# One-hot matrices of the x1 loop built by one VectorE instruction per tile, with the weight as a second scalar

### What does this kernel compute?

```python
def _L1_gnn_ref(feat, src, dst, iw, ow, ...):          # N = 6250 nodes, H = 256
    h = (feat - mean) * jax.lax.rsqrt(var + EPS) * gamma + beta
    feat_in = h @ W_in + b_in
    feat_out = h @ W_out + b_out
    a_in = jax.ops.segment_sum(feat_in[src] * iw[:, None], dst, num_segments=N)
    a_out = jax.ops.segment_sum(feat_out[dst] * ow[:, None], src, num_segments=N)
    xi = jnp.concatenate((a_in, a_out), axis=1) @ W_x2i + b_x2i
    hh = h @ W_h2h
    ...                                                # sigmoid gate, tanh, mix
x = _layernorm(x + _L0_gnn_ref(...))                   # this is x1
x = _layernorm(x + _L1_gnn_ref(x, ...))
```

### Which lines change?

In the loop over x1 VectorE builds each weighted one-hot of the sum by destination with one instruction, (iota is_equal location) times weight, with both scalars taken per lane, straight into `onehot_w`; ScalarE no longer takes part, and its semaphore goes. A group takes four such instructions in place of one of 512 columns, and they stand behind the wait on `sums` that stood behind the one-hot before. The one-hots of the sum by source are built by four instructions of 128 columns with one scalar per lane instead of one of 512 columns with two tensors.

```diff
-            def weigh(i, r):                        # ScalarE
-                act.wait_ge(s_flags1, R * i + r + 1)
-                act.wait_ge(k["sums"], R * i + r + R - 1)
-                for u in range(U):
-                    w = srt[:, bass.ds(UT * i + U * r + u, 1), WIN]
-                    ins = nc.scalar.activation(onehot_w[:, r % 2, u, :], onehot[:, r % 2, u, :], ACT.Copy, scale=w)
-                ins.then_inc(k["scaled"], 1)
...
             def in_round(i, parts, following):
                 for r in range(R):
-                    weigh(i, r)
                     if r < parts:
                         take_part(3 * (i - PART0) + r, r)
...
             def in_group(i, r, blocks):             # VectorE
-                t = bass.ds(UT * i + U * r, U)
-                dve.wait_ge(k1["scaled"], R * i + r + 1)
-                V.tensor_tensor(onehot[:, r % 2, :, :], srt[:, t, SLOC:SLOC + 1].to_broadcast([P, U, P]),
-                                iota_row[:, :].unsqueeze(1).to_broadcast([P, U, P]), ALU.is_equal
-                                ).then_inc(s_flags1, 1)
                 dve.wait_ge(k1["sums"], R * i + r + R - 1)
+                for u in range(U):
+                    one = bass.ds(UT * i + U * r + u, 1)
+                    loc, w = (srt[:, one, n:n + 1].rearrange("p t o -> p (t o)") for n in (SLOC, WIN))
+                    ins = V.tensor_scalar(onehot_w[:, r % 2, u, :], iota_row[:, :], loc, w, ALU.is_equal, ALU.mult)
+                ins.then_inc(k1["scaled"], 1)
                 for n in range(2):
                     add1(blocks[2 * r + n], 2 * r + n, LAG + 2 * R * i + 2 * r + n)
...
                 loc = out_ring[n % 3].rearrange("p (u f) -> p u f", f=XR)[:, :, XD:XR]
-                V.tensor_tensor(hot_out[:, n % 2, :, :], loc.to_broadcast([P, U, P]),
-                                iota_row[:, :].unsqueeze(1).to_broadcast([P, U, P]), ALU.is_equal
-                                ).then_inc(qs["hot"], 1)
+                for u in range(U):
+                    ins = V.tensor_scalar(hot_out[:, n % 2, u, :], iota_row[:, :], loc[:, u, :], None, ALU.is_equal)
+                ins.then_inc(qs["hot"], 1)
```

More of the change, by code:

```diff
@@ L261, in build @@
         s_vec, s_ready = sem("s_vec"), sem("s_ready")
-        s_flags1 = sem("s_flags1")
         pt = {n: sem(f"s_part_{n}") for n in ("sum", "turns", "copied", "gates", "made")}
@@ L666, in _ @@
             nc.scalar.copy(bn_t, ps[0][:, :]).then_inc(s_bn_t, 1)
-            k = loops["in"]
-            def weigh(i, r):
-                act.wait_ge(s_flags1, R * i + r + 1)
-                act.wait_ge(k["sums"], R * i + r + R - 1)
-                for u in range(U):
-                    w = srt[:, bass.ds(UT * i + U * r + u, 1), WIN]
-                    ins = nc.scalar.activation(onehot_w[:, r % 2, u, :], onehot[:, r % 2, u, :], ACT.Copy, scale=w)
-                ins.then_inc(k["scaled"], 1)
             def take_sum(b, c):
@@ L695, in in_round @@
                         take_sum(3 * (i - PART0 + 1) + r - 1, r - 1)
-            with act.Fori(0, PART0) as i:
-                in_round(i, 0, 0)
             act.wait_ge(qs["added"], 2 * LAG + PAIRS)
@@ L704, in _ @@
             in_round(PART0 + NB // 3, 1, 0)
-            with act.Fori(PART0 + NB // 3 + 1, ROUNDS) as i:
-                in_round(i, 0, 0)
             def copy_turned(b):
```

### Where does the old version spend its time?

The page is one execution under the profiler, slowest core; times in us unless marked ns, Lnnn a source line. Parts: engine busy times, 40 slices in busy tenths (PEclk is TensorE's granted clock), DMA queues, the critical chain, the costliest instruction groups (busy, mean ns, idle before and its releaser), DMA issues.

```text
span 4322.0 us, 73318 instructions
## 1 busy us (share of the span) xinstructions
PE 3163.1 (73%) x12521; PEld 2324.7 (54%) x12522; DVE 2917.2 (67%) x7385; ACT 1777.0 (41%) x5411; POOL 2969.3 (69%) x3056
## 2 busy tenths in 40 slices
PE   6567777777776776666666666588888888878698
PEld 2155555555555665444445445477767775445432
DVE  8589999999997655555555555466666665444367
ACT  7366666666665323333333333322222222233233
POOL 7577777777777147777777777777777777666511
PEclk9799999999999888888887887799999999988788
DMA  3144553333336762222222222477877776555754
GB/s 104 58 105 110 110 110 105 103 103 104 103 103 89 221 214 102 102 102 103 103 103 103 103 102 102 138 246 243 250 238 243 246 243 192 157 158 155 110 167 139
DMA packets 386342, 614.93 MB, mean 142 GB/s; under 512 B 180498, under 2 KB 206844, under 8 KB 386044
## 3 DMA queue, kind: packets, MB, share of 16 engines
q0 software_dynamic: 133632, 366.51, 29.7%
q1 hardware_dynamic: 252668, 247.96, 19.0%
HBM read 421.83 MB, written 192.40 MB: 142 GB/s over the span
## 4 chain that ended last, share of the span: by engine, by line
PE 24%; issue 22%; POOL 18%; DMA 16%; DVE 12%; ACT 4%; DVEq 3%; ACTq 1%; POOLq 1%; SPq 0%
POOL rows_buf L522 15%; DMA edge_rows<-rows_buf,idx_out 8%; PE ps L911 5%; PE ps L940 4%; DMA rows_buf<-x_rows,idx_stage 4%; PE ps L921 4%; PE ps L851 4%; DMA msg<-edge_rows 2%; POOL msg L473 2%; DVE msg L1301 2%; ACT rows_buf L646 2%; DMA rows_buf<-in_x,idx_stage 2%; PE ps L836 1%; PE ps L983 1%; POOL edge_rows L556 1%
## 5 line engine op out<-in xcount | busy, mean ns | idle before, releaser
L522 POOL DMA_INDIRECT rows_buf<-x_rows,idx_stage x928 | 960.3, 1035 | 369.7 <-issue 218.4
L522 POOL DMA_INDIRECT rows_buf<-in_x,idx_stage x928 | 903.6, 974 | 322.0 <-issue 277.3
L556 POOL DMA_INDIRECT edge_rows<-rows_buf,idx_out x928 | 914.6, 986 | 301.0 <-issue 197.6
L785 PE MATMUL ps<-rows_buf,onehot_w 128*128 128x256 f32 x1856 | 580.0, 394 | 371.3 <-ACT onehot_w L620 169.9
L646 ACT ACTIVATE rows_buf<-ps,srt 128x257 f32<-128x257 f32 x928 | 399.6, 476 | 795.2 <-PE ps L851 520.2
L615 ACT ACTIVATE msg<-rows_buf,srt 128x64 f32<-128x64 f32 x2088 | 523.9, 334 | 408.1 <-DMA rows_buf<-in_x,idx_stage 404.6
L911 PE MATMUL ps<-rows_buf,onehot_w 128*128 128x257 f32 x1856 | 504.2, 419 | 229.6 <-ACT onehot_w L676 148.5
L676 ACT ACTIVATE onehot_w<-onehot,srt 128x128 f32<-128x128 f32 x928 | 296.5, 390 | 762.8 <-DVE onehot L1417 694.7
L785 PEld LDWEIGHTS ps<-rows_buf,onehot_w 128*128 128x128 f32 x1856 | 335.9, 191 | 501.0 <-issue 267.9
L851 PE MATMUL ps<-acc,onehot 128*128 x1856 | 572.3, 464 | 3.1 <-ACT rows_buf L646 3.1
L787 PE MATMUL ps<-msg,onehot 128*128 128x256 f32 x1856 | 555.0, 381 | 0.0
(11 more groups left out here) (244 smaller groups left out, 4236.3 us busy)
## 6 DMA issues: line engine op xcount, KB each, us to landing
msg<-edge_rows SPq DMA_DIRECT2D x232, 516.0 KB, 4.4
edge_rows<-prod SPq DMA_DIRECT2D x104, 258.0 KB, 7.0
gate_parts<-msg SPq DMA_DIRECT2D x49, 512.0 KB, 3.5
srt<-gate_parts SPq DMA_DIRECT2D x49, 512.0 KB, 3.3
rows_buf<-in_x,idx_stage POOLq DMA_INDIRECT x928
edge_rows<-rows_buf,idx_out POOLq DMA_INDIRECT x928, 2.4
rows_buf<-x_rows,idx_stage POOLq DMA_INDIRECT x928
srt<-rec_list SPq DMA_DIRECT2D x464, 8.0 KB
```

The costliest lines, as they stand in the source:

```text
L522: pool.indirect_dma_start(out=rows_buf[:, U * r + u, 0:width], out_offset=None, in_=table, in_offset=bass.IndirectOffsetOnAxis(ap=idx_stag ...
L556: pool.indirect_dma_start(out=rows_dram, out_offset=bass.IndirectOffsetOnAxis(ap=idx_out[:, r, u:u + 1], axis=0), in_=rows_buf[:, U * r + ...
L785: pe.matmul(bank[:, 0:D], onehot_w[:, r % 2, u, :], rows_buf[:, U * r + u, 0:D], start=u % 2 == 0, stop=False, skip_group_check=True)
```

### What were the times without the change?

| what | value |
|---|---|
| time, median of 3 runs | 4312.93 us (4308.24 to 4318.36) |
| the profiled execution's own time | 4323.8 us |
| its span in the profile | 4322.0 us |
| TensorE busy | 3163.1 us, 73% |
| GpSimd busy | 2969.3 us, 69% |
| VectorE busy | 2917.2 us, 67% |
| ScalarE busy | 1777.0 us, 41% |
| L522 gathers from x1, 928 | 960.3 us, 1035 ns each |
| L676 weighting of one-hots, ScalarE, 928 | 296.5 us, 390 ns each |
| largest shares of the chain that ended last | PE 24%, issue 22%, POOL 18%, DMA 16%, DVE 12% |

### What was expected?

GpSimd was taken to pace the double part and hand-overs the gate part. Savings of 27 us over 39 rounds and 13 us over 16 rounds summed to 40 us, giving 4272 us, range 4222 to 4332 us.

### Did it help?

Run time went up by 1.9%.

The changed kernel takes 4396.38 us (median of 4 runs, 4390.86 to 4396.76) against 4315.65 us for the kernel before in the same comparison: a ratio of 1.0186, 95% interval 1.0172 to 1.0200, so it is 81 us slower. The profiled execution has a span of 4395.0 us, 73.0 us more than the one of before.

A forecast was written before the change was run, and what follows sets the result against it.

The forecast's parts named there:

- GpSimd sets the pace before: Double part: 296 gathers of 1.05 us plus 0.30 us idle each fill 400 us; VectorE needs about 18.5 us per round.
- The compare of two SBUF tensors holds gathers up, and the new form will not: Double part: gathers take 1.27 us beside the compare, 0.95 us clear of it; 1.25 us per gather makes 20.0 us per round.
- ScalarE's weighting paces nothing: Double part: ScalarE's weighting leaves but sets no pace; its latency only sometimes holds a matmul.
- I take the two-scalar form to cost the same: Double part: two-scalar one-hots cost as single-scalar ones; ten groups add 1.8 us per round, VectorE needs 20.3 us.
- The one-scalar form by source: Double part: four single-scalar instructions of 128 columns take 0.87 us together where one of 512 takes 0.69 us.
- A need of 20.3 us gives a round of 20.9 us: Double part: with VectorE at 20.3 us, rounds take 20.9 us, 0.7 us less over 39 rounds, 27 us.
- 13 us in the gate part: Gate part: hand-overs set the pace; one fewer saves 0.8 us per round, 13 us over 16 rounds.
- The way to the other side: Double part: two-scalar instructions of about 0.3 us hold up GpSimd; 1 us lost per round, about 4350 us; slower: chance 0.20.

### Why was the prediction wrong?

The main cause of the slowdown is VectorE's own time. The forecast was 4272 us, 40 us faster; the kernel became 81 us slower. Of the 73 us between the two profiles, 60.5 lie in the double part of the loop over x1: the first 39 of its rounds of 16 gathers each, in which both sums run. There the new one-hots cost VectorE 3.6 us more per round, where 1.8 us had been counted. VectorE needed 22.1 of 23.1 us of a round and took the pace over from GpSimd. With the second scalar left out of the one-hots by destination (the weight is then missing from the sum) the kernel took 4316.6 us, against 4321.2 for the kernel before beside it: all of the loss was gone. Another 14.6 us lie in the loop behind the double part, and their cause stays open.

- *GpSimd sets the pace before, one gather every 1.35 us, and VectorE needs about 18.5 us of 21.6.* Right. With one-hots by source not made at all, VectorE was relieved, GpSimd's gathers filled 391 of 400 us again, and the round fell to 20.6 us.
- *The compare of two SBUF tensors holds gathers up, and the new form will not.* Right in mechanism. From 3040 to 3440 us a gather took 1.05 us before, 0.95 us after, and 0.98 to 0.99 us in the kernels where one of the two compares was kept. In the kernel before, 105 gathers of that stretch took 1.00 us or more: all of them started inside a compare, and all ended 0.81 to 0.82 us after it. The Trainium skill, "SBUF — State Buffer", section "Who interferes with whom", says that a VectorE instruction with two SBUF inputs contends with a GpSimd one that reads SBUF; the longer gathers beside the compare agree with it. But VectorE had no time to spare for the new form, so the shorter gathers bought nothing.
- *ScalarE's weighting paces nothing.* Nothing speaks against it: TensorE's waits for it became waits for VectorE (154.0 us over the loop for ScalarE before; 458.6 instead of 164.8 us for VectorE after). No run takes the weighting away and leaves VectorE's work as it was.
- *"I take the two-scalar form to cost the same", 1.8 us per round in all.* This is the step that failed. Against 0.61 us for the compare, the four two-scalar instructions take 1.08 us up to the next start and begin 0.12 us later behind VectorE's copy of the gather indices: 0.59 us per group, 2.4 us for the four groups of a round. The one-scalar form by source was sized right: 0.20 us more per group, 1.2 us per round. In the time of the double part the second scalar alone costs 0.067 us per instruction (read from a fixed column of ones, 869.4 us against 827.7 without it), and its address, computed from the loop's register, 0.049 us more (899.9 us).
- *A need of 20.3 us gives a round of 20.9 us, 27 us less in the double part.* Too good by 0.3 us: the rounds measured lie 0.7 to 1.1 us above the need in the kernels where VectorE paces. The kernel without the second scalar ran at nearly the price that the forecast assumed (a need of 20.5 us), and gained 12 us in the double part, not 27, with a round of 21.2 us. So even with the right price the change would have been about neutral.
- *13 us in the gate part, the 16 rounds behind the double part, from one hand-over less.* Wrong: the loop behind the double part took 508.2 us instead of 493.6. Without the second scalar, and with the same hand-over less, it took 492.3 us: a gain of 1 us, not 13. The kernel with only the one-hots by source changed took 507.4 us there, with that code untouched, so the 14.6 us are not shown to come from the new one-hots.
- *The way to the other side: two-scalar instructions of about 0.3 us each, a round of 22.5 us, 4350 us.* Half of it came true, the price (0.27 us start to start), without the lock on GpSimd that was tied to it. From the price alone, 18.5 + 4 x (4 x 0.3 - 0.61) + 6 x 0.18 us make 22.0 us and not 22.5.

Each half of the change cost little by itself: with the one-hots by source alone the double part took 842.5 us, with those by destination alone 849.8 us, against 839.4 before and 899.9 with both. The added needs of 1.2 and 2.2 us per round fit one at a time into the 3 us that VectorE had spare; together they do not.

The price could have been read beforehand. Seven two-scalar instructions of 256 columns stand in the timeline of the kernel before:

```profile
1502.52 2.35 DVE L1271 TENSOR_SCALAR acc<-rows_buf,mv,rstd 128x256 f32<-128x256 f32 x7
```

With 0.41 us for the last one they started every 0.32 us. One-scalar instructions in that trace took 282 ns with 128 columns and 482 ns with 512, 0.52 ns per column, so 128 columns less make about 0.26 us start to start. Four groups at 4 x 0.26 less 0.61 us and six at 0.2 us are 2.9 us, a need of 21.4 us: VectorE would have filled the old round. These scalars have fixed addresses, so the 0.7 us per round of the computed address do not show in the row.

### What carries over to other kernels?

Price an instruction form by a row with the same number of scalar operands and the same kind of addresses, start to start; one wide instruction split into four pays the fixed part four times. Two costs that each fit into an engine's slack need not fit together, so sum them per round against that slack first. Moving work from an idle engine (ScalarE, 0.24 of the stretch busy) to one that needs 86% of a round has to buy more than it costs there; here it did not.

### What did the runs show of the hardware?

- A second scalar per lane added about 58 ns from start to start to an instruction of 128 columns (four of them 1.04 us instead of 0.81), and 67 ns each to the time of the double part. An address computed from the loop's register for it added about 38 ns more by VectorE's rows (four of them 1.08 us, and a start 0.22 instead of 0.11 us behind the index copy), and 49 ns to the time.
- One-scalar instructions on one SBUF source run at 0.52 ns per column (282 ns with 128, 482 with 512), while the additions and compares with two tensors grow by 1.06 ns per column (420 ns with 257, 690 with 512). The page "SBUF — State Buffer" of the Trainium skill says, in the section "Who interferes with whom", that `tensor_scalar` can enter a mode that uses the port pair shared with GpSimd, and that whichever of the two issues first then keeps the other out for its whole instruction. Here it was mostly VectorE that was held. From 3040 to 3440 us, 91 of the changed kernel's 692 one-hot instructions took over 60 ns more than the median of their form (281 and 345 ns), up to 569 ns, and 83 of them ended 0.99 to 1.06 us after the start of a gather. It cost little: a group of four by source with such an instruction in it took 0.82 us up to the next start, one without 0.79. The gathers kept their 0.95 us (the longest took 1.02), and the part of GpSimd's idle time between them that no wait explains rose only from 0.305 to 0.345 us each. The compare with two SBUF inputs held up GpSimd more: 1.05 us per gather on average.
- TensorE's granted clock from 3040 to 3440 us was 0.98 before, 0.94 in the changed kernel, and 1.00 without the one-hots by source. In the kernel before it stood at the lower of its two levels (1.2 GHz) five times, for 17 us in all; in the changed kernel 13 times, for 44 us, and each fall came shortly after an idle stretch of TensorE, of 1.9 to 2.5 us before and of 2.9 us in the changed kernel. A matmul by destination took 396 ns before and 415 ns in the changed kernel, and TensorE's busy time rose from 18.4 to 19.5 us per round. How much of the longer round is due to that was not separated.
- In the part of the loop behind the double part, VectorE's register load from `block_dst` took 607 ns in the kernel before and 1.02 to 1.06 us in the changed kernel and in all six of its variants that were run, also where the code of that part is unchanged. At 0.4 us for each of 16 rounds that is 7 us; why it is longer was not tried. The kernel without the second scalar has it too and yet took 492.3 us there, so what makes the 14.6 us stays open.

The median and extremes of that load before, and in the kernel with the one-hots by source alone changed:

```profile
L1136 DVEq TENSOR_LOAD <-block_dst x17: 597/607/649, 3650.6 to 4058.3; - x17
```

```profile
L1136 DVEq TENSOR_LOAD <-block_dst x16: 610/1026/1043, 3662.2 to 4070.8; - x16
```
